# First attention rebuilt, values ahead of the expert layer, five ring slots, a later residual

## Chip, cores and metric

The kernel runs on one core of a Trainium2 chip. The metric is device time in microseconds (us), lower is better. A core has five engines that run their own instruction streams in order and meet only at semaphores: TensorE (PE in the profile, its weight loads PEld), VectorE (DVE), ScalarE (ACT), GpSimd (POOL) and SyncE (SP, here the queue that issues most DMAs).

## What is computed

16 sequences of 64 tokens with 128 channels pass through four layers, each added to its input. The reference, cut to its main lines (`_layernorm` has no weights):

```python
x = x + _L0_xattn_ref(_layernorm(x), ctx, ctx, ...)   # channel attention: 4 heads of 32x32 scores over 64 tokens,
                                                      # two sets (global, local) of scales and biases on q, k, v;
                                                      # result 2 * (att_global + att_local) * wp + bp
x = x + _L0_ffn_ref(_layernorm(x), ...)               # 32 experts choose 8 tokens each per sequence, weigh and merge them
                                                      # into one row, 129 -> 512 (gelu) -> 128, and scatter back
x = x + _L1_xattn_ref(_layernorm(x), ctx, ctx, ...)   # 16 heads of 64, rotary q and k, window of 32 back, softmax
x = x + _L1_ffn_ref(_layernorm(x), ...)               # each token goes to the best of 8 experts, 128 -> 512 (relu) -> 128
```

## The kernel before

Everything is in fp32. The 1024 tokens lie as 8 tiles of 128 (two sequences each), `x3` and `xn3` with tokens on the partitions, `xnT` and `cxT` with channels on them. Each engine's program is written out by hand in one block; the order of its code is the order in which it runs, and each wait names a semaphore and a count.

First attention: DVE takes the statistics of `x` (`moments`), POOL raises them to the power -0.5 (`inverse_root`), DVE normalises (`apply_norm`) and multiplies and adds the query scales and biases for both sets (`q0`). POOL makes the keys `k0` from the context, except for the last add. PE makes the scores of a set `g` from `q0` and `k0` (64 matmuls, 32x32 blocks); DVE subtracts the maximum, ACT exponentiates, DVE normalises and transposes 32x32 blocks; DVE and ACT copy them into a block-diagonal `bd`; PE multiplies the scaled context `v0T` by it; DVE multiplies by 2 `wp` and adds to `x`, to which POOL has added `bp`.

Then DVE normalises again (`xn_ready`), PE transposes, ACT copies to `xnT`, PE makes the gate logits, DVE the top 8 of each expert (`psel`), PE the merged rows, which go through a copy `mE` and four more transposes to the expert inputs `mT` (`mT_ready`). The expert layer runs 8 groups of 4 experts: `hidden(g)`, `turn_hidden(g)` and `expert_outputs(g)` on PE, a copy and the gelu on ACT, the bias on DVE. Weights of a group (two DMAs of 1 MB) go to a ring of 6 slots; all first six groups are issued at once on SP's queue, groups 6 and 7 when a slot comes free.

Work for the second attention is spread between: 8 key units (`keys(0..7)`, each two 128x512 matmuls, then a `rotary` pair on DVE and a `rotate` pair on POOL) and 8 value units (`values(0..7)`, a 1024-wide ACT copy each). In before, keys stand among the first attention and the expert rounds, `values(0)` and `values(1)` at the end of the expert layer, values 2 to 5 between it and the transposes of the next normalisation, and values 6 and 7 after the queries. A rotary writes a buffer that the rotate before it must have read.

The second attention runs over the 8 tiles: PE scores, DVE `mask_and_max`, POOL subtracts the maximum (`shift`), ACT exponentiates, DVE `normalise`, PE transposes and attends, and after `project_out` DVE adds the `residual` and its statistics, POOL the power (`row_inverse_root`), DVE the `row_norm`. SP's queue also carries a store of blank rows (`sorted_x`), the mask, and a table `sort`, which DVE casts (`tri`, `base`) ahead of the first query rotary. The last layer sorts tokens by expert and is not touched by the change.

## Time and profile before

| | us |
|---|---|
| median of 3 runs (lowest, highest) | 249.82 (249.38, 251.60) |
| the profiled execution | 251.78 |
| its span, first to last instruction | 249.60 |
| PE busy, share of the span | 177.4, 71% |
| DVE busy | 171.6, 69% |
| POOL busy | 103.8, 42% |
| ACT busy | 90.5, 36% |

Busy times are of the whole span, and no engine is near it. A row of a timeline gives start and duration of one instruction (or of several alike), then the idle time of its engine before it and who ended it. The granted clock is that of TensorE as a share of its full 2.4 GHz; 0.50 is the lower of its two levels, 1.2 GHz.

### The profile page before, as it was taken

Reading aid. Unit: us, or ns where it says so; the run is one execution under the profiler, and the core shown is the slowest. Engines: PE = TensorE matmul, PEld = TensorE weight load, DVE = VectorE, ACT = ScalarE, POOL = GpSimd, SP = SyncE. Lnnn points to the kernel's source line nnn. Section 1 sums busy time; section 2 is a strip of 40 time slices with the busy share of each in tenths; the row PEclk is TensorE's granted clock in tenths of the full one; section 3 lists DMA queues with packets and bytes.
Section 4 is the critical chain, followed back from the end, with each engine's and each line's share of the span. In section 5 each row is a group of like instructions: output and inputs, shape, how many; then the busy total and the mean of one; then the engine's idle time right before and its main releaser. Section 6 shows DMA issues by size and latency. Waiting matters only on the chain. (4 is left out here: it accounts for less than half of the span.)

```text
span 249.6 us, 7127 instructions
## 1 busy us (share of the span) xinstructions
PE 177.4 (71%) x2911; PEld 125.5 (50%) x2911; DVE 171.6 (69%) x362; ACT 90.5 (36%) x153; POOL 103.8 (42%) x92
## 2 busy tenths in 40 slices
PE   0283729376979997989892588788786521899991
PEld 0133228212334654444362587677676510799991
DVE  2999996976544513819999979959856443477860
ACT  0410230101332452430413276455775202476750
POOL 7954305133344400307999431333300770034644
PEclk9998577866899999899999599889999965599999
DMA  6999999992049400000000000000970011221000
GB/s 249 404 427 421 419 423 415 261 183 37 0 140 416 165 4 0 0 3 0 1 4 3 3 5 3 5 3 3 347 333 3 32 44 46 55 78 38 26 19 7
DMA packets 12288, 31.35 MB, mean 126 GB/s; under 512 B 1361, under 2 KB 8531, under 8 KB 9953
## 3 DMA queue, kind: packets, MB, share of 16 engines
q1 hardware_dynamic: 11520, 29.85, 34.1%
q0 software_dynamic: 736, 1.07, 1.3%
q8 instruction: 23, 0.38, 0.6%
q14 instruction: 9, 0.07, 0.1%
HBM read 27.36 MB, written 4.00 MB: 126 GB/s over the span
## 5 line engine op out<-in xcount | busy, mean ns | idle before, releaser
L331 POOL TENSOR_TENSOR r<-r 128x512 f32<-128x512 f32 x16 | 20.4, 1272 | 47.8 <-DVE r L557 47.6
L809 PE MATMUL ps<-cxT,wk 128*128 128x512 f32 x32 | 22.9, 861 | 11.2 <-DMA wk<-in_wk 11.1
L556 DVE TENSOR_TENSOR r<-ps,con 128x1024 f32<-128x1024 f32 x16 | 19.5, 1221 | 15.5 <-PE ps L809 11.4
L390 POOL DMA_INDIRECT out<-r,token x15 | 14.7, 980 | 26.8 <-DVE token L778 25.4
L356 POOL TENSOR_TENSOR r<-r,small 128x1024 f32<-128x1024 f32 x8 | 15.2, 1902 | 25.3 <-DVE small L662 25.3
L469 ACT COPY r<-ps 64x512 f32<-64x512 f32 x32 | 18.5, 579 | 7.5 <-PE ps L975 6.7
L332 POOL TENSOR_TENSOR r<-r 128x512 f32<-128x512 f32 x16 | 20.3, 1270 | 0.0
L1090 PE MATMUL ps<-r 128*128 128x128 f32 x120 | 18.5, 304 | 1.5 <-ACT r L495 1.5
L557 DVE TENSOR_TENSOR r<-ps,con 128x1024 f32<-128x1024 f32 x16 | 19.4, 1213 | 0.0
L809 PEld LDWEIGHTS ps<-cxT,wk 128*128 128x128 f32 x32 | 7.9, 270 | 22.0 <-issue 21.0
L1090 PEld LDWEIGHTS ps<-r 128*128 128x128 f32 x120 | 16.8, 217 | 2.5 <-ACT r L495 2.5
L975 PE MATMUL ps<-con,r 128*128 128x128 f32 x64 | 10.5, 316 | 9.9 <-DVE r L668 9.9
L1023 PE MATMUL ps<-wo,xnT 128*128 128x128 f32 x128 | 16.7, 286 | 0.4 <-ACT xnT L489 0.3
L965 PE MATMUL ps<-r 32*64 32x64 f32 x1024 | 13.9, 240 | 4.3 <-issue 1.8
L802 PE MATMUL ps<-wv,cxT 128*128 128x512 f32 x32 | 16.4, 660 | 0.0
L1023 PEld LDWEIGHTS ps<-wo,xnT 128*128 128x128 f32 x128 | 15.8, 201 | 1.0 <-ACT xnT L489 1.0
L405 ACT COPY r<-ps 128x1024 f32<-128x1024 f32 x8 | 8.1, 1013 | 22.0 <-PE ps L802 22.0
L965 PEld LDWEIGHTS ps<-r 32*64 32x64 f32 x1024 | 12.4, 137 | 7.4 <-issue 4.5
L1098 PE MATMUL ps<-r 128*128 x120 | 15.8, 276 | 0.0
L783 DVE TENSOR_TENSOR r<-ps,r 128x512 f32<-128x512 f32 x15 | 10.4, 692 | 7.7 <-PE ps L1090 4.3
L311 POOL TENSOR_TENSOR rstd<-rstd,expo 128x4 f32<-128x4 f32 x6 | 6.2, 1036 | 21.9 <-DVE rstd L537 21.9
L809 PE MATMUL ps<-xnT,wq 128*128 128x512 f32 x32 | 14.3, 599 | 1.2 <-ACT xnT L421 1.2
(166 smaller groups left out, 366.2 us busy)
## 6 DMA issues: line engine op xcount, KB each, us to landing
r<-in_w SPq DMA_DIRECT2D x16, 1024.0 KB, 16.7
r<-in_fw SPq DMA_DIRECT2D x2, 2048.0 KB, 10.5
sorted_x<-rows SPq DMA_DIRECT2D x1, 2423.5 KB, 33.7
r<-sorted_x SPq DMA_DIRECT2D x15, 65.5 KB, 1.8
rows<-in_rows SPq DMA_DIRECT2D x1, 648.0 KB, 6.6
x<-in_x SPq DMA_DIRECT2D x1, 512.0 KB, 3.6
cx<-in_ctx SPq DMA_DIRECT2D x1, 512.0 KB, 4.3
cxT<-in_ctxT SPq DMA_DIRECT2D x1, 512.0 KB, 7.4
```

The source lines that it names most:

```text
L331: nc.gpsimd.tensor_tensor(dst(n, 2 * c), rc[r][:, 0], rs[r][:, 1], ALU.subtract)
L332: nc.gpsimd.tensor_tensor(dst(n, 2 * c + 1), rc[r][:, 1], rs[r][:, 0], ALU.add).then_inc(rot_done, 1)
L356: nc.gpsimd.tensor_tensor(sm[:, t % 3], sm[:, t % 3], each(mx1[:, t % 2], S), ALU.subtract).then_inc(s1_shifted, 1)
L469: nc.scalar.copy(pT[64 * u:64 * u + 64].rearrange("p (i h) m -> p i h m", h=2)[:, :, h], ps[64 * h:64 * h + 64, 4:6].rearrange("p a (i m) ...
L556: nc.vector.tensor_tensor(rc[r].rearrange("p o (b s) -> p (o b) s", s=S), src, over(cos, 16), ALU.mult)
L557: nc.vector.tensor_tensor(rs[r].rearrange("p o (b s) -> p (o b) s", s=S), src, over(sin, 16), ALU.mult).then_inc(proj_read, 1)
L802: ins = mm(ps[:, values_bank(t) + h], cxT[:, t * P:t * P + P], wv[:, 512 * h:512 * h + 512], start=True, stop=True)
L809: ins = mm(ps[:, bank_of(unit) + o], w[:, (2 * c + o) * P:(2 * c + o) * P + P], src[:, 512 * n:512 * n + 512], start=True, stop=True)
L965: ins = mm(ps[64 * u:64 * u + 64, h, c * S:c * S + S], qr[q, 2 * c + o, t * P + u * S:t * P + u * S + S], kr[q, t // 4, 2 * c + o, m + u * ...
L1023: ins = mm(ps[:, 6, 0:D], o1T[:, c], wo[:, c * D:c * D + D], start=(c == 0), stop=(c == 7))
L1090: ins = mm(ps[:, 4 + b % 2, c * P:c * P + P], fwb[:, b % 2, c * P:c * P + P], xsT[:, b * P:b * P + P], start=True, stop=True)
L1098: ins = mm(ps[:, 2 + b % 2, 0:D], hT1[:, b % 2, c * P:c * P + P], fw2[:, bass.ds(place[b] + c * P, D)], start=(c == 0), stop=(c == NF - 1))
```

## The change

In the first attention the queries lose their scale and bias. ACT normalises `x` directly (per-tile scale and a folded shift `shiftn`); the query scale is applied to the scores by DVE in one instruction that also adds the scores of the query bias (`bk0`, made by 8 matmuls a set and copied by ACT). All four key instructions are on DVE. `2 wp` goes into the softmax's normalisation, `bp` into the value product as a matmul with a constant `share`, and the product runs on the 32x32 blocks themselves; `bd` and its copies are gone, and one DVE add per half puts the result into `x`.

The merged rows come out transposed at once, so `mE`, its copy and its four transposes go. Values 0 to 3 stand ahead of the expert layer, keys 3 to 6 in its rounds, keys 7 and values 4 behind it, values 5 among the queries. Expert outputs are copied and transposed in two halves. On SP's queue experts 0 and 1 are loaded at the start, experts 2 to 4 after a wait for the value product (`att0_ready`), then `wq` and `wo`, then groups 5 to 7, first half on `h_ready`, second on `o_done`; the bias table, the blank store, the mask and the sort table stand behind them. `cols` is loaded from ACT's queue. In the second attention `normalise(t + 1)` stands ahead of `residual(t - 1)`.

The core of the diff:

```diff
         def values_bank(t):
-            return (2, 2, 0, 2, 0, 2, 2, 0)[t]
+            return 2 if t == 6 else 0
...
-            for dst, src, s in ((x, "x", x_in), (cx, "ctx", cx_in), (rows, "rows", rows_in), (cxT, "ctxT", cxT_in), (cols, "cols", cols_in),
-                                (wk, "wk", wk_in), (con, "con", con_in)):
+            for dst, src, s in ((x, "x", x_in), (rows, "rows", rows_in), (cx, "ctx", cx_in), (cxT, "ctxT", cxT_in), (wk, "wk", wk_in),
+                                (wv, "wv", wv_in), (con, "con", con_in)):
...
+                if g >= RING:
+                    sp.wait_ge(h_ready, g - RING + 1)
                 sp.dma_start(in_ring[r][:, 0], a["w1"][:, g]).then_inc(ring_in[r], 16)
+                if g >= RING:
+                    sp.wait_ge(o_done, g - RING + 1)
                 sp.dma_start(in_ring[r][:, 1], a["w2"][:, g]).then_inc(ring_in[r], 16)
-            for g in range(RING):
+            for g in range(2):
                 experts(g)
-            sp.dma_start(wv[:], a["wv"]).then_inc(wv_in, 16)
-            sp.wait_ge(s0_ready, 2)
+            sp.wait_ge(att0_ready, 1)
+            for g in range(2, RING):
+                experts(g)
             sp.dma_start(wq[:], a["wq"]).then_inc(wq_in, 16)
             sp.dma_start(wo[:], a["wo"]).then_inc(wo_in, 16)
+            for g in range(RING, NG):
+                experts(g)
             sp.dma_start(cx[:], a["fb2"]).then_inc(fb2_in, 16)
             sp.wait_ge(blank_ready, 2)
             sp.dma_start(sorted_x.rearrange("(b p) d -> p b d", p=P), over(blank, FREE_ROW // P + 1)).then_inc(blank_stored, 16)
-            for g in range(RING, NG):
-                sp.wait_ge(o_done, g - RING + 1)
-                experts(g)
...
-            rotate(1, to_keys)
             inverse_root(1)
-            for unit in range(2, 2 * HG):
+            for unit in range(1, 2 * HG - 1):
                 rotate(unit, to_keys)
             inverse_root(2)
+            rotate(2 * HG - 1, to_keys)
...
+                for t in range(4 * h, 4 * h + 4):
+                    ins = nc.scalar.activation(xn3[:, t], x3[:, t], ACT.Identity, bias=shiftn[:, t:t + 1], scale=rstd[:, t:t + 1])
+                ins.then_inc(xn0_ready, 1)
+            def copy_bias_scores(g):
+                act.wait_ge(bk0_ready, g + 1)
+                nc.scalar.copy(bk0[:, g], ps[:, 2:4, 0:NT * CD]).then_inc(bk0_copied, 1)
...
+                link(nc.vector.scalar_tensor_tensor(e0[:, m].rearrange("p (u t) e -> p u (t e)", u=2), ps[:, 4 + 2 * g:6 + 2 * g, 0:NT * CD],
+                                                    cols[:, COL_WQ + g:COL_WQ + g + 1], bk0[:, g], ALU.mult, ALU.add))
...
+                link(nc.vector.tensor_tensor(new, new, ps[:, 4:8, 4 * CD * h:4 * CD * h + 4 * CD].rearrange("p c (t d) -> p c t d", d=CD), ALU.add))
                 moments(h)
...
             for t in range(NT):
                 if t + 2 < NT:
                     mask_and_max(t + 2)
+                if t + 1 < NT:
+                    normalise(t + 1)
                 if t >= 1:
                     residual(t - 1)
                 if t == NT - 1:
                     find_slots(0, 0, 4)
-                if t + 1 < NT:
-                    normalise(t + 1)
...
+            for g in range(2):
+                pe.wait_ge(e0T_ready, g + 1)
+                for t in range(NT):
+                    for u in range(2):
+                        for h in range(CH):
+                            c = slice(32 * h, 32 * h + 32)
+                            ins = mm(ps[64 * u:64 * u + 64, 4 + h, t * CD:t * CD + CD],
+                                     v0T[c, g, t * P + u * S:t * P + u * S + S], e0T[c, (g * 2 + u) * NT + t], start=False, stop=(g == 1 and t == NT - 1))
+            ins.then_inc(att0_ready, 1)
+            values(1)
+            keys(1)
+            values(2)
...
-                if g in (1, 3):
-                    keys(6 + g // 2)
-                if g == RING:
-                    pe.wait_ge(proj_read, 2 * HG)
-                    pe.wait_ge(wv_in, 16)
-                    values(0)
+                if g in (0, 2, 4, 5):
+                    keys({0: 3, 2: 4, 4: 5, 5: 6}[g])
+                if g == NG - 2:
+                    turn_outputs(0)
             expert_outputs(NG - 1)
-            values(1)
...
-            for t in range(2, 6):
-                values(t)
+            keys(2 * HG - 1)
+            values(4)
```

How the order moves, at three places. First VectorE, from the end of the first statistics to the first softmax; before, L544 is the normalisation, L566 and L567 the queries, L569 the last key add, L556 and L557 a rotary pair:

```order
L544 TENSOR_SCALAR xn<-x,mv,rstd 128x128 x8
L566 TENSOR_TENSOR wq<-xn,rows 128x1024
L567 TENSOR_TENSOR wq<-wq,rows 128x1024
L566 TENSOR_TENSOR wo<-xn,rows 128x1024
L567 TENSOR_TENSOR wo<-wo,rows 128x1024
L569 TENSOR_TENSOR r<-r,rows 128x1024
L556 TENSOR_TENSOR r<-ps,con 128x1024
L557 TENSOR_TENSOR r<-ps,con 128x1024
L576 TENSOR_REDUCE small<-ps 128x16
```

and now, where L575 is the folded shift, L580 to L584 the keys and L590 the query scale on the scores:

```order
L575 SCALAR_TENSOR_TENSOR small<-mv,rstd 128x4
L580 TENSOR_TENSOR r<-cx,rows 128x1024
L575 SCALAR_TENSOR_TENSOR small<-mv,rstd 128x4
L582 TENSOR_TENSOR r<-r,rows 128x1024
L583 TENSOR_TENSOR r<-cx,rows 128x1024
L584 TENSOR_TENSOR r<-r,rows 128x1024
L590 SCALAR_TENSOR_TENSOR xnT<-ps,cols,r 128x512
L592 TENSOR_REDUCE small<-xnT 128x16
```

The normalisation and the query instructions are off VectorE, the keys are on it, and the rotary has moved behind the softmax.

Second, TensorE from the value product to the first expert round; before, L840 is the value product, L809 a key unit, L850 the transposes of x, L860 the gate, L865 and L872 the merge, L876 the extra transposes, L884 the first expert product:

```order
L840 MATMUL ps<-r 64x128 x32
L809 MATMUL ps<-cxT,wk 128x512 x2
L850 MATMUL ps<-con,xn 128x128 x8
L860 MATMUL ps<-xnT,cols 32x256 x4
L809 MATMUL ps<-cxT,wk 128x512 x2
L865 MATMUL ps<-con,gates 128x128 x2
L872 MATMUL ps<-xn,gates 32x128 x16
L876 MATMUL ps<-con,r 128x128 x4
L884 MATMUL ps<-r 32x512 x4
L809 MATMUL ps<-cxT,wk 128x512 x2
L884 MATMUL ps<-r 32x512 x4
```

and now, where L873 is the value product, L815 a value unit, L822 a key unit, L884 the transposes and L915 the first expert product:

```order
L873 MATMUL ps<-r 64x32 x128
L815 MATMUL ps<-wv,cxT 128x512 x2
L822 MATMUL ps<-cxT,wk 128x512 x2
L815 MATMUL ps<-wv,cxT 128x512 x2
L884 MATMUL ps<-con,xn 128x128 x8
L895 MATMUL ps<-xnT,cols 32x128 x8
L822 MATMUL ps<-cxT,wk 128x512 x2
L815 MATMUL ps<-wv,cxT 128x512 x2
L901 MATMUL ps<-con,gates 128x128 x2
L906 MATMUL ps<-gates,xn 128x32 x16
L915 MATMUL ps<-r 32x512 x8
```

Two value units stand ahead of the transposes and one ahead of the merge; the extra transposes and the key unit between the first two expert products are gone.

Third, VectorE in one round of the second attention; before, L659 and L662 are the mask and maximum, L672 to L676 the residual, L666 to L668 the normalisation, L682 the row norm:

```order
L659 SCALAR_TENSOR_TENSOR r<-ps,r 128x1024
L662 TENSOR_REDUCE small<-r 128x16
L672 TENSOR_TENSOR wk<-x,ps 128x128
L674 BN_STATS stats<-wk 128x6
L675 BN_AGGR wk<-stats 128x2
L676 TENSOR_SCALAR rstd<-wk 128x1
L666 TENSOR_REDUCE small<-r 128x16
L667 RECIPROCAL small<-small 128x16
L668 TENSOR_TENSOR r<-r,small 128x1024
L682 TENSOR_SCALAR wv<-wk 128x128
```

and now, each line number 10 higher:

```order
L669 SCALAR_TENSOR_TENSOR r<-ps,r 128x1024
L672 TENSOR_REDUCE small<-r 128x16
L676 TENSOR_REDUCE small<-r 128x16
L677 RECIPROCAL small<-small 128x16
L678 TENSOR_TENSOR r<-r,small 128x1024
L682 TENSOR_TENSOR wk<-x,ps 128x128
L684 BN_STATS stats<-wk 128x6
L685 BN_AGGR wk<-stats 128x2
L686 TENSOR_SCALAR rstd<-wk 128x1
L692 TENSOR_SCALAR wv<-wk 128x128
```

The normalisation has moved from between the residual and the row norm to ahead of both.

## Rows read from the trace of the kernel before

**Rows 1.** Busy time by stretch: PE, PEld, DVE, ACT, POOL, granted clock, DMA, GB/s

```profile
26.00:30.00 4.00, 3.92 (x12) 1.17 (x5) 3.86 (x8) 1.26 (x2) 2.49 (x2) 0.50 1.01 418
0.00:47.84 47.84, 22.05 (x340) 13.41 (x340) 40.29 (x82) 7.83 (x10) 24.27 (x21) 0.85 0.98 387
47.84:60.97 13.13, 8.37 (x54) 3.47 (x54) 10.18 (x24) 2.09 (x5) 4.60 (x4) 0.63 0.92 131
60.97:98.41 37.44, 33.96 (x417) 17.04 (x417) 15.59 (x17) 14.26 (x21) 10.42 (x9) 0.95 0.32 121
139.44:192.00 52.56, 42.29 (x1282) 38.97 (x1283) 40.93 (x70) 32.08 (x56) 14.64 (x12) 0.93 0.21 84
```

**Rows 2.** Timeline of VectorE, first attention: start, us, line, operation [idle before]

```profile
7.11 8.71 DVE L544 TENSOR_SCALAR xn<-x,mv,rstd 128x128 f32<-128x128 f32 x8
15.85 1.23 DVE L566 TENSOR_TENSOR wq<-xn,rows 128x1024 f32<-128x1024 f32 x1
...
28.72 0.68 DVE L583 TENSOR_REDUCE small<-xnT 128x16 f32<-128x512 f32 x1
...
30.44 0.71 DVE L587 STREAM_TRANSPOSE r<-xnT 128x512 f32<-128x512 f32 x1
...
44.06 0.87 DVE L532 BATCH_NORM_STATS2 stats<-x 128x6 f32<-128x128 f32 x4
...
45.47 2.37 DVE L544 TENSOR_SCALAR xn<-x,mv,rstd 128x128 f32<-128x128 f32 x8
```

**Rows 3.** Timeline of GpSimd, its first key instruction

```profile
8.36 2.34 POOL L317 TENSOR_TENSOR r<-cx,rows 128x1024 f32<-128x1024 f32 x1
```

**Rows 4.** Timeline of TensorE, first attention and gate

```profile
18.48 1.28 PE L830 MATMUL ps<-r,wq 64*32 64x32 f32 x128 [0.82 <-DVE wq L567]
...
26.21 3.78 PE L809 MATMUL ps<-cxT,wk 128*128 128x512 f32 x4
...
41.97 1.98 PE L809 MATMUL ps<-cxT,wk 128*128 128x512 f32 x4
...
49.67 1.08 PE L860 MATMUL ps<-xnT,cols 128*32 128x256 f32 x8 [0.68 <-ACT xnT L421]
```

**Rows 5.** Timeline of ScalarE: the scaled context, and a 128x128 copy

```profile
11.15 2.37 ACT L400 ACTIVATE r<-cxT,cols 128x1024 f32<-128x1024 f32 x2
...
156.44 0.27 ACT L474 COPY xn<-ps 128x128 f32<-128x128 f32 x1
```

**Rows 6.** Timelines of VectorE and TensorE from the gate to the expert inputs

```profile
50.82 0.48 DVE L606 TENSOR_SCALAR r<-ps,cols 128x256 f32<-128x256 f32 x1 [0.73 <-PE ps L860]
...
57.48 0.90 PE L872 MATMUL ps<-xn,gates 64*32 64x128 f32 x32 [0.46 <-ACT gates L427]
...
60.23 0.69 DVE L623 COPY r<-ps 128x512 f32<-128x512 f32 x1 [1.44 <-PE ps L876]
```

**Rows 7.** Timeline of TensorE: two rounds of the expert layer and its last

```profile
82.52 1.04 PE L884 MATMUL ps<-r 128*32 128x512 f32 x8
...
84.97 1.04 PE L884 MATMUL ps<-r 128*32 128x512 f32 x8
...
91.41 1.08 PE L901 MATMUL ps<-r 128*32 128x128 f32 x32 [0.43 <-ACT r L445]
```

**Rows 8.** Timelines of VectorE and GpSimd: the first query rotary

```profile
111.27 1.23 DVE L556 TENSOR_TENSOR r<-ps,con 128x1024 f32<-128x1024 f32 x1 [6.04 <-PE ps L809]
...
113.70 1.27 POOL L331 TENSOR_TENSOR r<-r 128x512 f32<-128x512 f32 x1 [9.78 <-DVE r L557]
```

**Rows 9.** Second attention: group of the residual's add (139.4 to 193.7); two timeline rows

```profile
L672 DVE TENSOR_TENSOR wk<-x,ps 128x128 f32<-128x128 f32 x7 | 2.0, 288 | 10.2 <-PE ps L1023 10.2
...
143.36 1.62 DVE L668 TENSOR_TENSOR r<-r,small 128x1024 f32<-128x1024 f32 x1
...
193.10 0.55 POOL L360 TENSOR_TENSOR wk<-rstd,expo 128x1 f32<-128x1 f32 x1 [6.12 <-DVE rstd L676]
```

**Rows 10.** DMA issues: the blank store, KB and us from issue to landing

```profile
sorted_x<-rows SPq DMA_DIRECT2D x1, 2423.5 KB, 33.7
```

More of the change, by code:

```diff
@@ L86, in build @@
         expo = sb("expo", NT)
-        small = sb("small", 320)
+        small = sb("small", 336)
+        share = sb("share", S)
         gates = sb("gates", 512)
@@ L707, in find_slots @@
                 nc.vector.tensor_reduce(slot[:, at], rank[:, at], AX, ALU.max, apply_absolute_value=True).then_inc(slot_ready, 1)
-            for unit in range(2 * HG, 3 * HG + 2):
+            for unit in range(2 * HG - 1, 3 * HG + 2):
                 rotary(unit)
@@ L856, in _ @@
             transpose_norm(0)
-            pe.wait_ge(xnT_ready, 2)
-            xj = xnT[:].rearrange("p (a j m) -> p j a m", a=2, j=4)
-            for j in range(4):
-                ins = mm(ps[32 * j:32 * j + 32, 6, 0:256], cols[:, COL_GW:COL_GW + E0], xj[:, j], start=True, stop=True)
+            for i in range(2):
+                pe.wait_ge(xnT_ready, i + 1)
+                for j in range(4):
+                    n = (4 * i + j) * P
+                    ins = mm(ps[32 * j:32 * j + 32, 6, i * P:i * P + P], cols[:, COL_GW:COL_GW + E0], xnT[:, n:n + P], start=True, stop=True)
             ins.then_inc(gate_ready, 1)
-            keys(4)
+            keys(2)
+            values(3)
             pe.wait_ge(psel_ready, 1)
@@ L1024, in project_out @@
                 ins.then_inc(att1_ready, 1)
-            for unit in range(2 * HG, 3 * HG + 2):
+            pe.wait_ge(xnT_ready, 3)
+            pe.wait_ge(wq_in, 16)
+            queries(2 * HG)
+            pe.wait_ge(xnT_ready, 4)
+            queries(2 * HG + 1)
+            values(5)
+            for unit in range(2 * HG + 2, 3 * HG + 2):
                 queries(unit)
             for t in range(6, NT):
-                pe.wait_ge(proj_read, 2 * HG + t - 3)
                 values(t)
```

250 lines of the change are left out of this document (124 added, 126 removed).

## Prediction

> **What bounds the kernel now.** I read the busy time by stage first [rows 1]. In the stretch up to 47.84 us (first attention) VectorE is busy 40.3 us and TensorE 22.1, and DMA is at 0.98 of its engines. From 60.97 to 98.41 (expert layer) TensorE leads with 34.0 of 37.4 us. From 139.44 to 192.00 (second attention) neither is full. So no one engine is the bound: a chain passes from engine to engine, and each stage ends when its last link does. The timeline of VectorE [rows 2] then gives the links of the first attention, GpSimd and TensorE [rows 3, 4] what stands beside them. Two things are to be seen there. The first normalisation takes 8.71 us for eight instructions while GpSimd multiplies keys from 8.36 us on [rows 3]; the same eight take 2.37 us at 45.47 [rows 2]. And VectorE carries nearly every step up to 36 us.
>
> All five terms below are ends of a chain: new time less old time of the same event.
>
> **A. First attention to the second normalised x: 47.84 -> 31.3, -16.5 us.** Statistics end at 7.11 as before [rows 2], GpSimd's row scales just before its 8.36 [rows 3]. The normalisation goes to ScalarE as eight 128x128 activations; the nearest row is a copy of that size, 0.27 us [rows 5], so 2.2 us, done by 10.2 beside VectorE. The 8.71 us and the query products leave VectorE; the key products come to it, four of 1.23 [rows 2]. Their inputs had landed by 8.36 [rows 3], and the table is now smaller and earlier: I take 7.5 (bounds 7.1 and 8.4). Global keys are ready at 7.5 + 2.5 + 0.2 for the folded mean = 10.2, local ones at 12.6. TensorE then makes the bias scores, 8 matmuls of 32x256; the nearest row has 4 of them in 1.08 us [rows 4], but only four column groups share the array there and eight blocks here, so 1.1 (bounds 0.6 and 2.2); 64 score matmuls take 1.28 [rows 4]. Scores: 12.6 and 15.0. The ScalarE copy of the second bias scores stands behind two 128x1024 activations of 2.37 [rows 5]: 11.3 + 0.6 + 2.4 + 0.6 = 14.9, just hidden; each 0.1 us later would show. VectorE: three instructions of 0.7 a group, 14.7 and 17.1; then four to the end of the transpose, 28.72 to 31.15 = 2.43 a group [rows 2], 19.5 and 22.0. The block-diagonal copies are gone. Rotary of key unit 0, two of about 1.2: 24.3. Meanwhile TensorE does keys 0 and values 0. One such unit took 3.78 us at 26.21, in a stretch of granted clock 0.50 (the lower of the two, 1.2 GHz), and 1.98 at 41.97 [rows 1, 4]; I take the mean, 2.9: 15.0 + 5.8 = 20.8, the output bias 1.1, two value products of 1.28: the second may start at 22.0 and ends by 24.5 (bounds 23.4 and 27). Then per half one add of 0.7 (the size of the 28.72 row) and statistics of 1.41 (44.06 to 45.47) [rows 2]: 28.8, and 2.37 of normalising: 31.2 to 31.3.
>
> **B. To the expert inputs: 13.1 -> 13.9, +0.8 us.** From 24.5 TensorE has three units queued ahead of the transposes (values 1, keys 1, values 2) where one stood before: 8.7 us, so 33.2, against x half ready at 30.1. This is where the values that leave the later stages are paid. Transposes 1.3, copy 0.6, gate 1.1: 36.2, i.e. 4.9 after x instead of 3.0 (50.82 - 47.84) [rows 6]. From the gate to the copy of the expert inputs took 60.23 - 50.82 = 9.4; a copy and four transposes behind the product's end at 58.38 leave it, 1.85 [rows 6]. Keys 2 and values 3 end at 42.0, with the routing (41.9), but ScalarE's copy of values 3 (1.0) now stands ahead of its gate copy: +0.7. 36.2 + 9.4 - 1.85 + 0.7 and the copy's own 0.69 = 45.2. Bounds: all units at 1.98, -2.2; all at 3.78, +5.
>
> **C. Expert layer: 37.4 -> 34.9, -2.5 us.** A round is 84.97 - 82.52 = 2.45 us [rows 7]. Eight rounds and four key units (1.95) are 27.4, the first product at the lower clock 0.9, the early output transposes 0.7, waits for the gelu at both ends 1.8: 30.8, against 92.49 - 60.97 = 31.5 [rows 7]. A rotary pair ahead of a round's bias add ends 3.7 us after its key unit with the gelu, and TensorE has 4.1 us of other work. The tail (two smaller output copies, half of the transposes and bias already done) is 4.1 instead of 5.9. Loads: the held groups 2 to 4 are 6 x 1.05 MB, at the 387 GB/s of [rows 1] 16.3 us after 24.5, so 41 to 43, before the layer starts at 45.2: the hold costs nothing, as the slack on group 2 is 20 us. Of groups 5 to 7 the second halves wait for a slot; group 5's is issued 8.3 us into the layer, is followed by a first half, and both take 5.4 us; it is wanted at 15.3. Group 7's is issued at 15.3 and wanted at 24.2. Bounds -5 and +3.
>
> **D. From the layer's end to the queries: -1.1 us.** VectorE waited 6.04 us, to 111.27, 12.9 after the layer [rows 8], since four value units and the transposes held TensorE. Now two units stand there and the transposes follow x at +6.4. But key unit 7 moved here: its rotary runs +6.9 to +9.2, GpSimd's two parts of 1.27 [rows 8] to +11.7, and the first query rotary reuses the buffer, so it starts at +11.75. Of the 6 us only 1.1 come out. Bounds -2.5 and +1, and the sort table (below).
>
> **E. Second attention: -0.3 us.** The residual waited for the output product 10.2 us in all [rows 9]; with the next softmax's normalisation ahead these waits are filled. Two new costs: the normalisation's product now starts while GpSimd subtracts the maximum, as in the one row of 1.62 [rows 9] against 1.22 (VectorE otherwise takes 1.2 for this size): +0.4 a round; and the row norm follows its residual directly, so it waits for GpSimd's 0.55 and two hand-offs, 0.67. A round is 2.45 + 2.7 + 0.4 + 0.95 + 0.67 + 0.34 = 7.5, not less than before. From 139.44: 5.5, 13.0, then three rounds to 35.6, and 16.7 for the last two (the exponential is late once, 1.8) to 52.3, against 52.6 [rows 1]. Bounds -2.2 (no collision) and +1.5.
>
> The Trainium skill, SBUF — State Buffer, section Who interferes with whom, says that a VectorE instruction with two SBUF inputs and a GpSimd one that reads SBUF exclude each other, the second waiting to the end of the first. By that rule the product waits 0.53 and takes 1.75: E would be +0.4 and the time 230.9; the row's 1.62 stays.
>
> **Sum.** -16.5 + 0.8 - 2.5 - 1.1 - 0.3 = -19.6 us. The profiled execution took 251.8 (span 249.6 and 2.2 around), so 232.2; the median of the runs lies 2.0 below it, 249.8, so **230.2 us** on that scale. The tail behind the second attention is not edited.
>
> **Rivals.** (1) *Sort table late.* On SP's queue the blank store (2423.5 KB) and then the sort table now stand behind group 7. The store took most of 47.84 to 60.97, at 131 GB/s [rows 1, 10]: 13 to 18.5 us. Group 7 lands near +23 in the layer, the third bias table +24.3, the store +37 to +43, the table a microsecond later; VectorE's casts want it at 34.9 + 6.4 = +41.3 and hold the rotary of unit 7. On time at the fast bound, 2.5 late at the slow one; with a slower ring 4: 234. (2) *Units at the lower clock* in A and B throughout: +4.5, 234.7. For it: 0.63 mean clock in 47.84 to 60.97 [rows 1]; against: TensorE has fewer gaps. (3) *Residual late and the five-slot ring do nothing or lose* (C and E at zero or above): 233. (4) *More comes out*: units at full clock, no collision, -2.2 and -1.9: 226. (5) *Slower than before*: TensorE stays at the lower of its two clocks (1.2 of 2.4 GHz) through the expert layer. Place: from 45 us. Price: 2.45 a round becomes about 4.9, eight rounds +19.6, nine units +1.8 each, less 3 of waits that it fills: +33, so 263; it decides once three fifths of that stretch are slow. For it: 0.63 in the stage ahead, after idle gaps; against: 0.95 in that layer now [rows 1], with the same work.
> The Trainium skill, TensorE: Matmul & The Clock Gate, section HAM oscillation, says that gaps between bursts of matmuls send the clock to half, so each stage starts slow; that is rival 5 if the gaps of the layer grow. The trace agrees for the stage before it.
>
> **Chances.** My forecast within 3 us: 0.57; rivals 1 to 3 (233 to 238): 0.21; rival 4 (below 227): 0.13; between 238 and 247: 0.03; no change: 0.03; rival 5: 0.03. About 1% is what a measurement of this kernel can tell from no change. Faster 0.94, same 0.03, slower 0.03. The range 224.5 to 237.5 leaves out the far ends of both sides, some 0.15.
>
> **What would show it.** VectorE's second normalisation starting near 28.8 (A); TensorE still on value or key units when half of x is ready (B); the first expert product near 45 and rounds of 2.45 (C); the first query rotary waiting for GpSimd, not TensorE (D); no wait for the output product but one for GpSimd ahead of the row norm, and 1.6 us products (E). Wrong would be: waits of TensorE on ring loads, a wait of the casts on the sort table, or a mean clock below 0.8 in the expert layer.

## The result, and the profile of the changed kernel

| | before | changed |
|---|---|---|
| median, us (lowest, highest) | 249.91 (249.38, 251.60) | 240.84 (237.96, 243.23) |
| the profiled execution | 251.78 | 237.96 |
| its span | 249.60 | 236.10 |
| PE, DVE busy, us | 177.4, 171.6 | 175.8, 159.5 |

Each median is of four runs. The ratio is 0.957, 95% interval 0.950 to 0.964: some 9 us faster, where 19.6 were forecast. 240.8 lies above the range of 224.5 to 237.5. (The ratio compares the fast runs of the two kernels, those within 1.5% of the fastest of their kind.) A second set of four runs gave 241.63 (238.59 to 242.37) and a ratio of 0.960 (0.947 to 0.973).

The windows by stretch of the changed kernel, cut at the events of the prediction's terms; columns as in [rows 1]:

```profile
0.00:37.21 37.21, 20.74 (x583) 12.84 (x584) 25.02 (x70) 11.51 (x19) 9.13 (x15) 0.91 0.66 264
37.21:49.57 12.36, 8.54 (x65) 5.17 (x63) 9.87 (x24) 3.67 (x6) 5.17 (x4) 0.88 0.99 413
49.57:86.05 36.48, 32.31 (x413) 16.14 (x414) 15.77 (x19) 12.50 (x20) 10.04 (x8) 0.95 0.89 252
125.97:179.44 53.47, 45.22 (x1282) 41.15 (x1283) 42.14 (x71) 32.18 (x57) 14.74 (x12) 0.88 0.21 82
```

Beside [rows 1] they give the account, all in us of the two profiled executions (of the changed kernel that is the fastest of the four):

| term | before | forecast | changed |
|---|---|---|---|
| A, to the second normalised x | 47.84 | 31.3 | 37.21 |
| B, to the expert inputs | 13.1 | 13.9 | 12.36 |
| C, expert layer | 37.4 | 34.9 | 36.48 |
| D, layer's end to first query rotary | 12.9 | 11.75 | 11.63 |
| E, second attention | 52.56 | 52.3 | 53.47 |

Of 6.1 us missing in the span, A holds 5.9; C and E add 1.6 and 1.2, B gives 1.5 back, and the rest, nearly all of it the unedited tail, gives 0.9. The timeline of TensorE, where A went (a row ends, in square brackets, with the engine's idle time before it and what ended that; "issue" is a wait for nothing that the profile names; the last figure ahead of the brackets counts records of the trace, two for each of these matmuls):

```profile
14.68 0.96 PE L845 MATMUL ps<-r,xn 64*32 64x32 f32 x62
18.77 0.83 PE L845 MATMUL ps<-r,xn 64*32 64x32 f32 x66 [3.13 <-issue]
19.53 3.49 PE L822 MATMUL ps<-cxT,wk 128*128 128x512 f32 x4
...
25.15 2.24 PE L873 MATMUL ps<-r 32*64 32x32 f32 x165
29.11 1.45 PE L873 MATMUL ps<-r 32*64 32x32 f32 x91 [1.72 <-issue]
```

TensorE stops twice in the middle of a run of equal matmuls, for 3.13 and 1.72 us, with all inputs there; the granted clock is 1.00 in both stops. VectorE waits behind it, in its timeline:

```profile
19.64 0.75 DVE L590 SCALAR_TENSOR_TENSOR xnT<-ps,cols,r 128x512 f32<-128x512 f32 x1 [3.33 <-PE ps L845]
...
30.60 0.69 DVE L608 TENSOR_TENSOR x<-x,ps 128x512 f32<-128x512 f32 x1 [1.65 <-PE ps L873]
```

Before had one such row in the first attention, 0.36 us, ahead of the last 42 of 128 score records:

```profile
23.94 1.14 PE L830 MATMUL ps<-r,wo 64*32 64x32 f32 x86 [4.18 <-DVE r L569]
25.44 0.70 PE L830 MATMUL ps<-r,wo 64*32 64x32 f32 x42 [0.36 <-issue]
```

Counted from TensorE's first instruction, 222 records lie ahead of it (8 + 128 + 86), and 222 ahead of the first stop of the changed kernel too (16 + 128 + 16 + 62), though the work is another. The DMA view of the changed kernel, cut to 16 to 17 us and 26 to 27 us, has in each one packet (its columns: packets, MB, share of 16 engines) that is no data:

```profile
q8 instruction: 1, 0.02, 6.7%
...
q8 instruction: 1, 0.02, 8.0%
```

They start some 2.2 and 2.6 us ahead of the two restarts; two more of the kind, near 20.3 and 30.2 us, come ahead of no stop. That is the trail that the experiments follow.

### The profile page after: what moved, and what is told of

It is laid out like the page before. It is cut to its first block and busy times, and to the rows that moved or that the text cites. A ratio compares the mean times of both kernels' runs of the same rounds, so it can differ in the third digit from the quotient of the medians.

```text
span 236.1 us, 7606 instructions
## 1 busy us (share of the span) xinstructions
PE 175.8 (74%) x3155; PEld 127.2 (54%) x3155; DVE 159.5 (68%) x353; ACT 91.7 (39%) x160; POOL 91.4 (39%) x88
## 5 line engine op out<-in xcount | busy, mean ns | idle before, releaser
L1052 PE MATMUL ps<-wo,xnT 128*128 128x128 f32 x128 | 18.4, 304 | 0.9 <-ACT xnT L497 0.6
L1124 PE MATMUL ps<-r 128*128 128x128 f32 x120 | 18.0, 298 | 1.3 <-ACT r L503 1.3
L1052 PEld LDWEIGHTS ps<-wo,xnT 128*128 128x128 f32 x128 | 17.2, 216 | 2.2 <-ACT xnT L497 2.2
L994 PE MATMUL ps<-r 32*64 32x64 f32 x1024 | 14.4, 244 | 5.1 <-issue 2.5
L1124 PEld LDWEIGHTS ps<-r 128*128 128x128 f32 x120 | 16.2, 210 | 2.3 <-ACT r L503 2.3
L994 PEld LDWEIGHTS ps<-r 32*64 32x64 f32 x1024 | 12.9, 140 | 8.1 <-issue 5.2
L822 PE MATMUL ps<-cxT,wk 128*128 128x512 f32 x32 | 17.2, 663 | 0.0
L815 PE MATMUL ps<-wv,cxT 128*128 128x512 f32 x32 | 16.5, 641 | 0.5 <-DVE r L565 0.5
L497 ACT COPY xnT<-ps 128x512 f32<-128x512 f32 x16 | 8.7, 589 | 19.5 <-PE ps L1018 19.5
L1018 PE MATMUL ps<-r 64*64 64x64 f32 x512 | 11.0, 235 | 6.9 <-DVE wk L682 4.9
L1132 PEld LDWEIGHTS ps<-r 128*128 128x128 f32 x120 | 14.5, 192 | 0.2 <-issue 0.2
L822 PE MATMUL ps<-xnT,wq 128*128 128x512 f32 x32 | 14.3, 596 | 0.0
## 6 DMA issues: line engine op xcount, KB each, us to landing
r<-in_fw SPq DMA_DIRECT2D x2, 2048.0 KB, 10.6
```

The source lines that it names most:

```text
L815: ins = mm(ps[:, values_bank(t) + h], cxT[:, t * P:t * P + P], wv[:, 512 * h:512 * h + 512], start=True, stop=True)
L822: ins = mm(ps[:, bank_of(unit) + o], w[:, (2 * c + o) * P:(2 * c + o) * P + P], src[:, 512 * n:512 * n + 512], start=True, stop=True)
L994: ins = mm(ps[64 * u:64 * u + 64, h, c * S:c * S + S], qr[q, 2 * c + o, t * P + u * S:t * P + u * S + S], kr[q, t // 4, 2 * c + o, m + u * ...
L1052: ins = mm(ps[:, 6, 0:D], o1T[:, c], wo[:, c * D:c * D + D], start=(c == 0), stop=(c == 7))
L1124: ins = mm(ps[:, 4 + b % 2, c * P:c * P + P], fwb[:, b % 2, c * P:c * P + P], xsT[:, b * P:b * P + P], start=True, stop=True)
L1132: ins = mm(ps[:, 2 + b % 2, 0:D], hT1[:, b % 2, c * P:c * P + P], fw2[:, bass.ds(place[b] + c * P, D)], start=(c == 0), stop=(c == NF - 1))
```

## Experiments

Three theories: **T1**, TensorE's instructions are late because the loads of expert weights fill the DMA engines; **T2**, a block of them takes its time to come, whatever the loads do; **T3**, both.

**Loads held.** The changed kernel loads groups 0 and 1 at once and holds 2 to 4. The first run holds 0 and 1 too, to the second scores; the second holds none; the third holds all to the value product.

```diff
+            sp.wait_ge(s0_ready, 2)
             for g in range(2):
                 experts(g)
             sp.wait_ge(att0_ready, 1)
```

> Expert groups 0 and 1 wait for the second scores as groups 2 to 4 wait for the value product; nothing else differs from the changed kernel, in which TensorE stood 3.13 us for nothing that the profile names, inside its second score set (15.64 to 18.77 us, an instruction transfer of 16 KB starting between 16 and 17 us among loads at some 425 GB/s), and 1.72 us inside the value product (27.39 to 29.11, transfer starting between 26 and 27 us, no loads). Theory T1, the instructions are late because the loads fill the DMA engines: the first stall falls below 0.4 us, the second (already without loads) is unexplained by it. Theory T2, a block of instructions takes a fixed time to come and tiny matmuls use up the one before it sooner: both stalls stay, 3.1 and 1.7. Theory T3, both: about 3.4 us from the start of one block to the arrival of the next without loads, some 2 us more under them: the first falls to about 1.2, the second stays near 1.7, the second normalised x ends some 1.9 us earlier than 37.2, and the time falls from some 238 to 236.

```diff
-            sp.wait_ge(att0_ready, 1)
             for g in range(2, RING):
```

> The wait of the loads of expert groups 2 to 4 for the value product is taken out, so they and the output weights run on from 18.5 us to about 36. The hold was forecast to cost nothing and to give nothing by itself. T1 and T3: the stall inside the value product, 1.72 us with the DMA engines idle, grows by some 2 us to 3.7 and the second normalised x ends near 39; the first stall stays at 3.1. T2: 1.72 stays, and the time stays within 1 us of the changed kernel (some 238).

```diff
-            for g in range(2):
-                experts(g)
             sp.wait_ge(att0_ready, 1)
-            for g in range(2, RING):
+            for g in range(RING):
```

> All ring loads, groups 0 to 4, wait for the value product; the rest is the changed kernel. Theory T3 (a block of TensorE's instructions takes about 3.4 us from the start of the block before it to its arrival, and more under loads): both dense products now run without loads, so the first stall is 1.2 us, as it was with groups 0 and 1 held to the second scores, and the second, 3.59 there and 1.72 in the changed kernel, is 0.5 to 1.2; the value product ends near 27.6, the second normalised x near 34.3 instead of 37.2, and the time is some 235. Groups 0 to 4 then land from 33 to 55 us, each before it is wanted (from 46.7 on). Rival, T2: the second stall does not depend on loads and stays at 1.7, the end at 35.3. Rival, late loads: TensorE waits for ring loads at the start of the expert layer, and the time is that of the changed kernel, 238, or above.

TensorE's timeline at the two stalls, with groups 0 and 1 held to the second scores:

```profile
16.83 0.76 PE L846 MATMUL ps<-r,xn 64*32 64x32 f32 x66 [1.21 <-issue]
17.52 1.98 PE L823 MATMUL ps<-cxT,wk 128*128 128x512 f32 x4
...
28.97 1.57 PE L874 MATMUL ps<-r 32*64 32x32 f32 x91 [3.59 <-issue]
```

With nothing held:

```profile
18.63 0.90 PE L844 MATMUL ps<-r,xn 64*32 64x32 f32 x66 [3.40 <-issue]
...
32.00 1.57 PE L872 MATMUL ps<-r 32*64 32x32 f32 x91 [4.69 <-issue]
```

With all held to the value product:

```profile
15.31 0.76 PE L843 MATMUL ps<-r,xn 64*32 64x32 f32 x66 [0.66 <-issue]
16.00 1.98 PE L820 MATMUL ps<-cxT,wk 128*128 128x512 f32 x4
...
24.98 1.56 PE L871 MATMUL ps<-r 32*64 32x32 f32 x91 [1.12 <-issue]
...
62.29 1.06 PE L913 MATMUL ps<-r 128*32 128x512 f32 x8 [1.17 <-DMA r<-in_w]
```

The first stall fell to 1.2 as T3 had it, against T1's 0.4 and T2's 3.1. The second rose to 3.59 in the first run, since the loads that were moved now ran beside it, which the expectation had overlooked, and to 4.69 with nothing held; with all held both are near 1. Over the runs here that leave TensorE's instructions as they are or move them by eight records, the first stall is 3.1 to 4.6 us where loads run beside it and 0.7 to 1.4 where none do. From TensorE's first instruction to VectorE's add to x: 19.08 us in the changed kernel (11.52 to 30.60), 19.08 with two groups held to the scores, 22.50 with nothing held, 16.05 with all held. These are single profiles: over the six with the changed kernel's loads at this stage and TensorE's instructions moved by eight records at most the stretch is 18.74 to 20.73, over the five with all held 16.05 to 16.99. So the hold, which the forecast took for free and of no use by itself, is worth some 2 to 4 us there, and 2 to 4.7 more if it is complete. Times: 243.85 (240.14 to 245.96), 245.33 (242.40 to 248.56) and 237.77 us (235.32 to 240.56); ratios 0.963 (0.956 to 0.971), 0.973 (0.962 to 0.983), 0.955 (0.938 to 0.973).

**The place.** The stalls come behind record 222 and, 255 records on, behind record 477, in every variant with unchanged instructions. The next two edits add matmuls that nobody reads on TensorE while it has nothing to do, 32 and 4 (64 and 8 records); the constant that they multiply is set earlier on GpSimd for it (not shown).

```diff
+            pe.wait_ge(share_ready, 1)
+            for _ in range(32):
+                mm(ps[0:64, 0, 0:CD], share[0:CD, :], share[0:CD, 0:CD], start=True, stop=True)
             pe.wait_ge(rows_in, 16)
             scores0(0)
```

> 32 matmuls of 64x32 on a constant (64 records of the trace), whose result nobody reads, run on TensorE at about 5 us, while it waits for its first keys; nothing later is changed. They shift the place in TensorE's instructions where a block ends. T2 and T3: the first stall moves to 64 records earlier in the work, from record 222 to the start of the second score set (about 158), begins near 14.2 us and ends near 18, some 3.5 us long; the second moves from 181 records into the value product to some 117, 1.0 to 1.7 us long. T1 alone, late by what the loads do at that time: the stall still begins near 15.6 and the records at which it falls do not move by 64. Time within 1 us of the changed kernel in all cases.

TensorE with 32 more:

```profile
17.14 0.58 PE L837 MATMUL ps<-r,rows 64*32 64x256 f32 x1 [2.64 <-issue]
...
23.07 0.27 PE L845 MATMUL ps<-r,xn 64*32 64x32 f32 x2 [3.65 <-issue]
```

The first stall moved by 64 records, to record 158 (16 + 128 + 14), and a second one came 128 records later, two records before the set's end: a dense run now holds two boundaries, not one. The value product has two as well, behind its records 101, as expected, and 229, of 1.98 and 1.79 us. It cost: 246.62 us (244.95 to 248.21), ratio 0.985 (0.978 to 0.993), which the expectation of an unchanged time did not have.

In most profiles another stall of this kind stands in the first scores of the second attention, ahead of the last 2 of 128 records: in 11 of the 13 with TensorE's instructions unchanged. The second profile of the changed kernel has it:

```profile
113.33 1.58 PE L994 MATMUL ps<-r 32*64 32x64 f32 x126 [1.10 <-ACT r L418]
116.29 0.32 PE L994 MATMUL ps<-r 32*64 32x64 f32 x2 [1.38 <-issue]
```

> The changed kernel again, beside the three on the same chip. By T3 the two stalls come at the same records, 222 and 477, as in its first profile, some 3 and 1 to 2 us long; the place of TensorE's stalls in the second attention is the same too, their length not. Time 238 to 243.

Four matmuls more should take that one away:

```diff
+            for _ in range(4):
+                mm(ps[0:64, 0, 0:CD], share[0:CD, :], share[0:CD, 0:CD], start=True, stop=True)
```

> Four matmuls of 64x32 on a constant, whose result nobody reads, run on TensorE near 4 us, while it waits for its first keys; the rest is the changed kernel. In most profiles of it and its variants TensorE stands 0.8 to 1.7 us with 126 of the 128 records of the first score set of the second attention done, and the last two come 2.5 to 3.3 us after the first 126 began; in two profiles with 64 and 38 records added ahead it does not. T3: a block of instructions ends there, and the one after it is called for when the block before ends, 128 records earlier, that is at the last value unit. Eight records more put that call two units of 2.5 us earlier and the stall goes: 128 records in one go, 1.6 us, the first masked softmax some 1.3 to 1.5 us earlier against the end of the expert layer (26.5 instead of 28.0 us). The two stalls of the first attention move by 8 records, to 214 and some 469, and stay 3 to 4 and 1 to 2 us long. Time: 1 to 1.5 us below the changed kernel, 237 to 240. Rival, T2 without places (TensorE stalls whenever it is fast): nothing moves, the stall stays after 126 records, and the time too.

```profile
13.55 0.83 PE L845 MATMUL ps<-r,xn 64*32 64x32 f32 x54
18.75 1.03 PE L845 MATMUL ps<-r,xn 64*32 64x32 f32 x74 [4.36 <-issue]
...
29.90 1.19 PE L876 MATMUL ps<-r 32*64 32x32 f32 x99 [2.03 <-issue]
...
111.98 1.59 PE L997 MATMUL ps<-r 32*64 32x64 f32 x128 [1.10 <-ACT r L418]
```

Stalls sit at records 214 and 469, eight earlier each, and the 128 records of the first scores run in one go; from the expert layer's add to the first masked softmax 26.46 us (87.34 to 113.80) instead of 28.03 (88.69 to 116.72). One profile without the stall would show little, as the first of the changed kernel has none either, and 26.46 too. But all four profiles with records added ahead are without it; and over all runs the stretch is 26.46 or 26.47 us in the six profiles without this stall and 27.92 to 28.41 in the eleven with it. The time is 240.25 us (238.58 to 241.30; ratio 0.960, 0.954 to 0.965): the 1.6 us lie within the spread of the runs. With the complete hold as well:

> The same four matmuls, and all ring loads behind the value product. T3: stalls of 0.7 to 1.2 us in the first attention at records 214 and 469, none at the first scores of the second attention; with the hold alone the time was 235.3 to 240.6, and the higher part had this stall or a slow clock behind it. Expected 235 to 237. Rival: the spread has another cause, and the time stays between 235 and 241.

It took 237.22 us (234.56 to 242.09), ratio 0.945 (0.939 to 0.951), against 240.25 for the run without the hold on the same chip (ratio 0.960, 0.954 to 0.965). So it beats the kernel before, and the four matmuls alone; the changed kernel itself did not run beside it, and had ratios of 0.957 and 0.960. That the four matmuls add to the hold (237.77 by itself) is not shown. The stalls were 1.00 and 1.75 us, none at the first scores, and TensorE waited 2.1 us in all for the ring.

**Loads late in the layer.** The timeline of the changed kernel has a wait for the ring, which the forecast's sums had excluded and which it had named as a sign of being wrong:

```profile
75.66 1.07 PE L915 MATMUL ps<-r 128*32 128x512 f32 x8 [1.63 <-DMA r<-in_w]
```

Two causes were tried: the store of blank rows beside it, and the order of half loads on SP's queue (`first_half` and `second_half` are the two loads of `experts`, each behind its own wait).

```diff
-            sp.wait_ge(blank_ready, 2)
-            sp.dma_start(sorted_x.rearrange(...
...
             sp.dma_start(rows[:, SORT_TRI:SORTS], a["sort"]).then_inc(sort_in, 16)
+            sp.wait_ge(blank_ready, 2)
+            sp.dma_start(sorted_x.rearrange(...
```

> The store of blank rows (2.4 MB) is issued behind the mask and the sort table instead of ahead of them, so behind a wait for four expert outputs; the rest is the changed kernel, in which TensorE waited 1.63 us for the second half of group 7, issued at 65.22 us and used at 75.66 while the store, issued at 66.07, ran beside it. Theory S, the store took the bandwidth: that wait is gone, the expert layer is 1.6 us shorter (36.4 to 34.8), the sort table lands near 75 instead of 91; time -1.6. Theory R, five slots make the ring itself late: the wait stays at 1 us or more and the time is that of the changed kernel.

```diff
             for g in range(RING, NG):
-                experts(g)
+                first_half(g)
+            for g in range(RING, NG):
+                second_half(g)
```

> On SP's queue the first halves of groups 5, 6 and 7 stand together ahead of their second halves; the rest is the changed kernel. There SP stood at the second half of group 5 until 58.26 us, with the first half of group 6 behind it, whose slot had been free since 53.2, and the DMA engines moved nothing from 56 to 58 us; the last half, issued at 65.22, landed behind 5 MB at 75.66, 1.63 us late. Theory Q, the queue's order made it late: the first halves are issued by 56.6, the last half lands near 70, no wait of TensorE for the ring, the expert layer falls from 36.4 to 34.8, time -1.6. Theory R, five slots come free too late whatever the order: 1 us or more of the wait stays.

TensorE with the store last, then with first halves first:

```profile
76.48 1.07 PE L915 MATMUL ps<-r 128*32 128x512 f32 x8 [1.39 <-DMA r<-in_w]
```

```profile
67.75 1.07 PE L922 MATMUL ps<-r 128*32 128x512 f32 x8 [0.57 <-DMA r<-in_w]
...
76.77 1.06 PE L922 MATMUL ps<-r 128*32 128x512 f32 x8
```

The store is not the cause: 1.39 stays. The order is most of it: the wait for group 7 is gone, 0.57 for group 5 came instead, and the layer took 36.0 us (51.66 to 87.66), not the 34.8 that was expected. Times 238.75 (238.17 to 240.24) and 240.80 (237.67 to 242.87), neither to be told from the changed kernel.

**Order of the second attention.**

```diff
                 if t + 2 < NT:
                     mask_and_max(t + 2)
-                if t + 1 < NT:
-                    normalise(t + 1)
                 if t >= 1:
                     residual(t - 1)
                 if t == NT - 1:
                     find_slots(0, 0, 4)
+                if t + 1 < NT:
+                    normalise(t + 1)
```

> In the second attention VectorE's normalisation goes back between residual and row norm, as before the change; the rest is the changed kernel. The forecast gave the new order -0.3 us; the changed kernel's trace has the stage 0.9 longer than before. Theory A, the new order itself costs: the 0.67 us of waiting ahead of each row norm and TensorE's waits of 4.9 us in all for the residual go, and the stage from the first masked softmax to the last residual falls from 53.5 to about 52.3; time -1. Theory B, the order is neutral and TensorE's stalls without a named cause (4.4 us in that stage) set the rounds: the stage stays within 0.4 of 53.5 and the waits for the output product return, some 10 us in all.

The stage took 52.67 us (126.95 to 179.62); with the new order 53.47 and, in the second profile, 52.02 (130.52 to 182.54). Within that spread the order is neutral, as the time is: 241.34 us (239.15 to 244.16). By itself 52.67 is nearer the 52.3 of theory A; but the new order took 51.95 to 54.47 us over all its runs, and a second run with the old order (below) 52.46. VectorE's waits for the output product came back, 10.2 us in all as in before, so filling them gains next to nothing; the longest row is

```profile
172.95 0.29 DVE L682 TENSOR_TENSOR wk<-x,ps 128x128 f32<-128x128 f32 x1 [4.35 <-PE ps L1052]
```

**Several at once.** Hold and store; the loads replanned (group 0 behind the second scores, first halves first, output weights late, store last), in the new and the old order; the same with all held; three edits of the first attention on top of hold and store; and one of these, the earlier key bias, on top of the run with all held.

> Both of the two edits: all ring loads behind the value product and the store of blank rows behind the sort table. If both theories hold (T3 and S): -2.9 and -1.6, some 233.5 against 238 for the changed kernel's profiled run. If the later loads run into the early rounds of the layer: waits of TensorE for ring loads, and not below 236.

> Only loads differ from the changed kernel: group 0 waits for the second scores, groups 1 to 4 for the value product, first halves of 5 to 7 ahead of their second halves, the query and output weights behind group 7, the blank store behind the sort table. With all groups held to the value product the stalls without a cause were 0.66 and 1.12 us, and TensorE then waited 2.8 us in all for the ring, which moved 18 MB from 26.5 to 73 us. Expected by T3 and Q together: first stall 0.7 to 1.2, second 1.1 to 2.0 (group 0 is still in flight when its block is called for), ring waits below 0.5, expert layer near 35; the second normalised x ends 3 us earlier than in the changed kernel and the time is some 233 to 234 against 238. Rival: group 0 hits the second block in full, the stall is 3 us or more and the time 236.

> The loads of the run before, and the second attention's normalisation back between residual and row norm, as before the change. If the new order costs (theory A: 53.5 us with it, 52.7 without, in one run each): 0.8 us less than the run before. If the spread of the stage comes from TensorE's stalls alone (theory B): the same time within 1 us, 52 to 53.5 for the stage in both.

> Only loads differ from the changed kernel: groups 0 to 4 all wait for the value product, first halves of groups 5 to 7 ahead of their second halves, query and output weights behind group 7, the blank store behind the sort table. With the hold alone the stalls were 0.66 and 1.12 us, the value product ended 16.05 us after TensorE's first instruction (19.08 in the changed kernel), and TensorE waited 2.8 us in all for the ring. Theory Q (the rest of the loss is the queue's order): these waits fall below 1 us, the expert layer with its ends takes 36 instead of 37.8, and the time is some 234, 1.5% below the changed kernel. Theory W (bandwidth: 17 MB from 26.5 us on at 0.4 MB a us end at 69 whatever the order): the waits stay above 2 us and the time is that of the hold alone, 235 to 240.

> The two edits of the run before, and three in the first attention: VectorE adds the global key bias ahead of the second folded mean (the first keys at 10.3 us instead of 11.5); value unit 0 stands between the two score sets; and 19 matmuls on a constant stand ahead of the value product, where TensorE is idle by then, so that the block boundary at record 350 falls at the product's start. T3: no stall in the second scores (their block has the value unit's time to come), which end near 17.3 instead of 19.6; none inside the value product, whose second half waits for VectorE alone and ends near 26.2; the add to x then follows the first rotary, at 26.9 instead of 30.6; second normalised x near 33.5, time some 233. T2 with a longer block time than 3.4 us, or a boundary one record off: a stall of 1 to 2 us at the last records of the product, and no gain over the run without these three edits.

> The run before, and the global key bias ahead of the second folded mean on VectorE. In the changed kernel GpSimd's second power took 2.00 us where VectorE's key product had started 0.10 us ahead of it, and 1.02 where the power had started first; VectorE waited 0.98 for it. Expected: the first keys 0.4 to 1.0 us earlier, the local ones no earlier, the second scores 0.3 us earlier; time the same within 1 us.

Medians in this order: 239.14, 239.98, 239.99, 242.07, 237.34, 242.25 us. None is below the hold with four matmuls, 237.22, from which 237.34 is not to be told; the times of 233 to 234 that were expected of most of them did not come. The first attention came out about as expected by T3 (stalls 1.00 to 1.35, then 1.09 to 2.34; the add to x at 26.9 to 28.9), but what it gained did not all reach the end. Three things that took it back show in the profiles. The ring: with all held and the queue in the better order TensorE still waited 0.93 us once, and 2.21 in the last. The stall at the first scores. And behind it the clock, in the eight query matmuls of the run with all held and the queue reordered. They took 5.40 to 6.70 us in five of the eleven profiles with that stall, and 3.70 in the other six and in the six without it:

```profile
113.38 0.47 PE L999 MATMUL ps<-r 32*64 32x64 f32 x2 [1.39 <-issue]
113.78 6.51 PE L827 MATMUL ps<-xnT,wq 128*128 128x512 f32 x8
```

```profile
113.80:120.20 6.40, 6.40 (x9) 2.50 (x8) 4.80 (x4) 1.06 (x1) 3.15 (x3) 0.56 0.01 4
```

The granted clock there is 0.56, near the lower of its two levels, and the first masked softmax is 7.9 us ahead of the second one (113.96 to 121.85), not 5.0 to 5.5 as where the eight took 3.70.

The three edits moved the stall as they should: none in the second scores, but one ahead of the last two records of the value product, the boundary having been put two records off, as the expectation named for the miss:

```profile
23.03 3.94 PE L874 MATMUL ps<-r 32*64 32x32 f32 x254
28.44 0.31 PE L874 MATMUL ps<-r 32*64 32x32 f32 x2 [1.48 <-issue]
```

These 254 records took 3.94 us, since the granted clock was 0.50 there (23.0 to 27.0), behind the gaps and the 19 extra matmuls; the add to x came at 28.79, not 26.9.

## Why the prediction was right and wrong

**A is the step that failed**, -10.6 us instead of -16.5. "64 score matmuls take 1.28" and "two value products of 1.28" were taken from [rows 4], where the 128 records run with long waits around them; the sum put two such sets, a bias set and two more close together without asking how fast the instructions come. They took 1.66 and, with the stalls inside, 4.92 us (14.68 to 19.60) and 5.41 (25.15 to 30.56). The stalls, 4.85 us in all, are most of the miss; in the first profile with all loads held they are 1.78, and the stretch up to the add to x is 3.0 us shorter. The row of 0.36 us in the profile of before was there to be seen, and no rival was built on it. The rest of A: x landed 0.7 us later (5.02, not 4.32), VectorE waited 0.98 for GpSimd's power (below), the local keys were ready at 13.78 instead of 12.6, and the first key unit ran at a clock of 0.56 behind the first stall (3.49 us). With groups 0 and 1 held it ran at 1.00 (1.98 us); over all runs it took 3.12 to 3.78 behind the stalls of 3.1 us and more, and behind the shorter ones 1.98 or 1.99 in six profiles and 3.47 and 3.57 in two.

The Trainium skill, Runtime: NRT & Kernel Launch, section Instruction fetch mechanics, says that instructions stream in blocks of 16 KiB (256 instructions) whose boundaries cost little, "mostly hidden". The size agrees with the packets of 0.02 MB and with stalls 128 or some 255 records apart, each record having a weight load beside it; the cost does not: 0.66 to 4.69 us here, where small matmuls follow one another without a wait.

**B**, 12.36 instead of 13.9. The units ahead of the transposes took 3.13, 1.88 and 1.88, not 2.9 each; x ended later too, so they hid behind it. Against that the merge, transposed at once, took 2.87 us instead of 0.90 in [rows 6].

**C**, 36.48 instead of 34.9. Rounds were 2.45 us as forecast. The missed term is the loads: "Group 7's is issued at 15.3 and wanted at 24.2" left out what stood ahead of it. It landed 26.0 us into the layer. SP stood at the second half of group 5 with a first half behind it that could have gone, and five halves then shared what was left. The first two products, both at the lower clock, took 3.64, where the sum put 0.9 on top of one of them; in before the first took 1.93 and the second, behind a key unit, 1.06.

**D** held: the first query rotary waits 2.67 us for GpSimd, as the chain through the last key unit said. Rival 1 came within 1.7 us: the sort table was issued at 83.67, landed some 7.0 later and was wanted at 92.36.

**E**, 53.47 instead of 52.3. Steady rounds are 7.4 us (one 7.83) against 7.5 in the sum. Of its two new costs one is there, 0.67 ahead of each row norm but the last; the other, products of 1.62 beside GpSimd, in three of seven rounds, not in each,

```profile
139.79 0.35 DVE L692 TENSOR_SCALAR wv<-wk 128x128 f32<-128x128 f32 x1 [0.67 <-POOL wk L357]
...
159.18 1.62 DVE L678 TENSOR_TENSOR r<-r,small 128x1024 f32<-128x1024 f32 x1
```

What the sum lacked is what they bring about on TensorE, whose attending waits for the later residual, five times, 4.9 us in all:

```profile
168.49 1.30 PE L1018 MATMUL ps<-r 64*64 64x64 f32 x64 [2.57 <-DVE wk L682]
```

The 0.9 us above before lies within what two profiles of the same kernel differ by in this stage (1.45 us), so that no cause of it is shown.

**The scale** missed too. The forecast took the median to lie 2.0 us below the profiled execution, as in before (249.8 and 251.8); the changed kernel's median lies 2.9 above the execution that was profiled. So the table holds 6.1 of the 10.6 us between 230.2 and 240.84, and the scale 4.5. The second profile, of 241.13 us and a span of 239.30, is nearer the median and shows where such executions lose more: A is 38.53, B 13.16, C 37.00, D 11.64, E 52.02, and from the layer's end to the first masked softmax it takes 28.03 instead of 26.46, the stall at the first scores.

**The rivals.** None happened as priced. Rival 2's place was right (units at the lower clock in A) but it came behind the stalls. Rival 3 came nearest in its sum: C gave 0.9 us and E lost 0.9. Rival 5 did not come: 0.95 in the expert layer. The range failed because every case in it took A's stage to be set by its chain of engines alone.

What stays open: why the block at the first scores is there in time in some executions (no stall in the first profile of the changed kernel) and not in others; why the clock falls behind that stall in some and not in others; and what part of the spread of 238 to 243 us these two make.

## What to carry to other kernels

When an edit packs many small matmuls together, count them against the rate at which instructions come, not only against the array: a stop inside a run of equal matmuls with no named cause, at a fixed record, is the sign. Keep bulk loads clear of such a stretch, or put a few large matmuls or a wait into it; a handful of idle matmuls ahead moves the boundary, and is worth trying where one falls two records before a set's end. And a load's landing is its place in the queue: add what stands ahead of it, and what its issuing engine is waiting for.

## What the runs showed of the hardware that was not expected

**Instructions compete with data.** The same 62 and 66 score records stand 0.66 to 1.35 us apart without loads and 3.1 to 4.6 us beside loads (411 GB/s in the changed kernel's first stall).

**Which of two comes first.** In the changed kernel GpSimd's power of 128x4 started 0.10 us behind a VectorE product with two SBUF inputs:

```profile
7.88 1.22 DVE L580 TENSOR_TENSOR r<-cx,rows 128x1024 f32<-128x1024 f32 x1
7.98 2.00 POOL L314 TENSOR_TENSOR rstd<-rstd,expo 128x4 f32<-128x4 f32 x1 [0.26 <-DVE rstd L545]
10.08 0.16 DVE L575 SCALAR_TENSOR_TENSOR small<-mv,rstd 128x4 f32<-128x4 f32 x1 [0.98 <-POOL rstd L314]
```

In the profile with all loads held the context happened to land later, and the product started 0.25 us behind the power:

```profile
7.58 1.02 POOL L312 TENSOR_TENSOR rstd<-rstd,expo 128x4 f32<-128x4 f32 x1 [0.26 <-DVE rstd L543]
7.83 1.22 DVE L578 TENSOR_TENSOR r<-cx,rows 128x1024 f32<-128x1024 f32 x1 [0.26 <-DMA cx<-in_ctx]
```

The power takes 1.02 when it is first and ends 0.88 us after the product when it is second, and so it is in all 17 profiles of the changed kernel and its variants (1.99 or 2.00 in 14, 1.02 in 3); the product keeps its 1.22 either way. The Trainium skill, SBUF — State Buffer, section Who interferes with whom, says that the shared port pair is an exclusive lock, which whoever issues first holds for the whole instruction; the power's two rows agree, and of the product these two show no wait. In the second attention, beside a subtraction that had started first, a product took 1.62 instead of 1.22 (159.18 us, above), where the prediction worked out 1.75 by the rule.
